# GpSimd's row gathers wait for landing at every eighth one, and the relation layer sums into eight PSUM banks without filler matmuls

### What is the reference?

```python
# layer 1, run for the edges in both directions
xl = x @ W.T + b
msgs = xl[src]
agg = jax.ops.segment_sum(msgs, dst, num_segments=num_nodes)
cnt = jax.ops.segment_sum(jnp.ones((src.shape[0],), x.dtype), dst, num_segments=num_nodes)
return agg / jnp.maximum(cnt, 1.0)[:, None]
...
# layer 2
hW = jnp.einsum('nd,rde->rne', h, weight)
msg = hW[edge_type, src]
m = jax.ops.segment_sum(msg, dst, num_segments=num_nodes)
deg = jnp.maximum(jax.ops.segment_sum(jnp.ones_like(dst, dtype=h.dtype), dst, num_segments=num_nodes), 1.0)[:, None]
return h @ sl_w.T + sl_b + m / deg
```

### Which lines change?

Ahead of gathers 8, 16, 24, ... of layers 1 and 2, counted through all three passes, GpSimd waits until the gather just before has landed. Layer 2's sums use all eight PSUM banks, that is four runs of four sums in place of three, and the three filler matmuls after each slot are gone.

```diff
 def gather_ahead(pool, m, to, table, index):
         if m >= HELD and m % AT_ONCE == 0:
             pool.wait_ge(agg_done, RING + SLOTS + m - HELD + AT_ONCE)
+        if m % GROUP == 0 and m > 0:
+            pool.wait_ge(*row_landed(m - 1))
         nc.gpsimd.indirect_dma_start(to, None, table,
                                      bass.IndirectOffsetOnAxis(index, 0)).then_inc(row_landed(m)[0], 16)
...
-    EDGE_PLAN, REL_PLAN = ((4, 5, 6, 7), 2, KHW), ((2, 3, 4, 5, 6, 7), 4, D)
+    EDGE_PLAN, REL_PLAN = ((4, 5, 6, 7), 2, KHW), (range(8), 4, D)
...
             m = 2 * SLOTS + n
             pe.wait_ge(*row_landed(m))
             aggregate_run(pe, n, 3 * SLOTS, l2_rows[:, m % HELD, 0:D], REL_PLAN)
-            keep_warm(psum[:, 0, :], 3)
```

### What did one profiled run look like?

How to read it: one execution, slowest core, us unless ns; L and a number is a source line. 1 busy time by engine, 2 the same in 40 slices (tenths; PEclk the granted TensorE clock), 3 DMA queues, 4 the chain that set the end, 5 groups by cost and what they waited for, 6 DMA issues and landing times. The chain is left out here.

```text
span 7969.2 us, 88694 instructions
## 1 busy us (share of the span) xinstructions
PE 6339.1 (80%) x26606; PEld 3759.7 (47%) x26606; DVE 5228.0 (66%) x11418; ACT 1233.8 (15%) x2942; POOL 4520.5 (57%) x4616
## 2 busy tenths in 40 slices
PE   1379999999647777788888799999999867777773
PEld 1136666666433333344444444444444445555552
DVE  8788999999966666644444444444444477777777
ACT  0022222222200000000000055500000032222221
POOL 1005555555367777777777611177777546666660
PEclk9999999999865566589888799999999989999997
DMA  0156666666633333354444544433333544444453
GB/s 8 62 206 175 177 179 177 179 177 179 173 112 97 96 99 98 100 125 132 131 131 132 129 159 162 161 108 103 102 101 102 110 147 114 117 117 114 114 112 98
DMA packets 451680, 1018.75 MB, mean 128 GB/s; under 512 B 122952, under 2 KB 212486, under 8 KB 444573
## 3 DMA queue, kind: packets, MB, share of 16 engines
q0 software_dynamic: 240960, 702.53, 32.3%
q1 hardware_dynamic: 210269, 310.65, 11.8%
HBM read 851.98 MB, written 160.61 MB: 127 GB/s over the span
## 5 line engine op out<-in xcount | busy, mean ns | idle before, releaser
L809 PE MATMUL psum<-rows,oh 128*128 128x257 f32 (+1 forms) x5280 | 2046.6, 491 | 556.2 <-DMA rows<-h_tab,src_i 200.1
L809 PEld LDWEIGHTS psum<-rows,oh 128*128 128x128 f32 x5280 | 1035.7, 228 | 1507.6 <-issue 900.4
L732 POOL DMA_INDIRECT rows<-qv_tab,src_i x880 | 840.3, 955 | 1210.7 <-SPq L2747 546.3
L818 DVE TENSOR_TENSOR acc<-acc,psum 128x257 f32 (+1 forms) x1760 | 741.9, 422 | 1096.2 <-PE psum L809 968.9
L1301 POOL DMA_INDIRECT rows<-xh_tab,src_i x880 | 868.8, 987 | 574.0 <-PE psum L1381 262.3
L751 POOL DMA_INDIRECT rows<-h_tab,src_i x880 | 909.2, 1033 | 291.2 <-issue 246.8
L751 POOL DMA_INDIRECT rows<-h_tab,wts x880 | 874.3, 994 | 268.1 <-issue 250.1
L751 POOL DMA_INDIRECT rows<-hw_tab,rel_i x880 | 864.2, 982 | 283.7 <-issue 267.7
L838 PE MATMUL psum<-ident,ones 128*128 128x512 bf16 x3730 | 1021.4, 380 | 0.0
L818 DVE TENSOR_TENSOR kh<-kh,psum 128x257 f32 x880 | 371.3, 422 | 639.2 <-PE psum L809 602.1
L1381 PE MATMUL psum<-rows,oh 128*128 128x272 f32 x1760 | 602.3, 460 | 197.6 <-issue 196.3
(11 more groups left out here) (413 smaller groups left out, 8703.6 us busy)
## 6 DMA issues: line engine op xcount, KB each, us to landing
wts<-hots SPq DMA_DIRECT2D x220, 256.0 KB
hw_tab<-acc SPq DMA_DIRECT2D x50, 1024.0 KB, 4.1
rows<-part_tab SPq DMA_DIRECT2D x50, 512.0 KB, 5.5
hots<-oh SPq DMA_DIRECT2D x74, 256.0 KB, 2.7
rows<-qv_tab,src_i POOLq DMA_INDIRECT x880, 3.7
rows<-h_tab,src_i POOLq DMA_INDIRECT x880, 2.8
rows<-h_tab,wts POOLq DMA_INDIRECT x880, 2.8
rows<-hw_tab,rel_i POOLq DMA_INDIRECT x880, 2.8
```

The costliest lines, as they stand in the source:

```text
L732: nc.gpsimd.indirect_dma_start(rows[:, b, 0:width], None, table, bass.IndirectOffsetOnAxis(index, 0)).then_inc(ring[b], 16)
L809: mm = nc.tensor.matmul(slot_bank(n, plan), oh[:, n % RING // GROUP, n % GROUP], row, start=True, stop=True)
L818: nc.vector.tensor_tensor(to, to, slot_bank(n, plan), ALU.add).then_inc(acc_done, 1)
```

### How fast was the old version?

| what | value |
|---|---|
| time, median of 3 runs | 7992.34 us (7989.09 to 7994.11) |
| the profiled execution's own time, its span | 7971.32 us, 7969.2 us |
| granted TensorE clock over the span | 0.895 |
| busy: PE / DVE / ACT / POOL | 80% / 66% / 15% / 57% |
| first gather of the three passes starts at | 2233.6, 3410.8 and 5188.9 us |
| last gather of the three passes starts at | 3409.6, 4552.0 and 6319.9 us |

### Did it help?

New time over old: 1.0898, so slower.

The changed kernel took 8707.54 us (median of 8 runs, 8700.13 to 8711.62) against 7990.72 us (median of 8, 7977.83 to 7994.43) for the kernel before. The ratio is 1.0898 with a 95% interval of 1.0887 to 1.091: slower by 717 us. The profiled execution has a span of 8695.4 us at a mean granted clock of 0.799, which is 726.2 us more than the 7969.2 us before.

A forecast was written before the change was run, and what follows sets the result against it. GpSimd's own issuing was taken to bound all three passes. From 7992 us, plus 576 for the waits, minus 40 hidden in older waits, plus 20 for TensorE delays, it forecast about 8550 us, range 8470 to 8660 us.

The forecast's parts named there:

- the price of one wait: GpSimd's gather path: next gather starts 0.2 us after a 2.8 us landing, costing 1.75 us a wait, 576 us for 329.
- hidden in waits that the first pass had anyway: First pass: about 40 us of the new waits fall into waits GpSimd already had there, so 40 us come off.
- the forecast's 20: Second pass: thinner work may lower TensorE's clock and let it delay GpSimd now and then, put at 20 us.
- gathers drawn out less: All three passes: gather time beyond 946 ns, some 140 us, may vanish; claimed only within the case for about 7950 us.
- The fillers and the banks: Layer 2: TensorE needs 1.19 us a slot at 1.2 GHz, under 1.47 us, so neither was worth time on the path.
- The strongest rival of the forecast: Gather passes: drained queue lands sooner, waits at most 0.3 us (99 us), about 7950 us; no separate chance, faster overall 3%.

### Why the direction was right and the time too low

The forecast was 8550 us, with a range of 8470 to 8660 us; measured were 8708 us, 717 us more than before where 558 were forecast.

**The main cause: GpSimd bounds the gather passes, and an ordinary one of the 329 new waits leaves it idle for about 2.56 us instead of 0.30.** The 2.56 us is read in layer 2's pass, 269.3 us over 105 waits. Three passes of 880 gathers are paced by the engine that issues them, at about 1.25 us each. A wait for the landing of the newest gather stops this engine for the rest of the flight and until it has started again. With the waits added to the kernel before and nothing else changed it took 8720 us, ratio 1.093 (1.0912 to 1.0948); with the other half of the change alone, eight banks and no fillers, 7983 us, ratio 1.0005 (0.9995 to 1.0014). The 24 row buffers were no help: buffers let the issuer run ahead of its consumers, and here the issuer itself stood still.

**The step that failed: the price of one wait.** The forecast took the flight from the trace (2.8 us, right) and said that the next gather starts 0.2 us after the landing, so a wait costs 2.8 + 0.2 - 1.25 = 1.75 us. The 0.2 us had no row behind it. In the trace of the changed kernel, TensorE begins with the awaited rows 2.82 us after the gather's start and GpSimd only 0.64 us later still; start to start it is 3.5 us, and a wait costs 2.56 - 0.30 = 2.26 us. Over 329 waits that is 744 us instead of 576, and this term alone would have moved the forecast from 8550 to 8718 us. That 8718 lies so near the measured 8708 us is in part luck, as the other misses in the table below nearly cancel. That the 3.5 us belong to the awaited gather, and not to emptying the queue, is shown by moving the wait. With each wait moved to the gather issued 1.25 us earlier, while a younger one was still in flight, the idle time at a wait of layer 2 fell to 1.33 us, with 3.49 us from start to start in the wait read there, and the kernel took 8241 us. With it moved to the third gather back most waits were met when they were reached (47 of 329 still left GpSimd idle) and the kernel took 8023 us. The clock is ruled out by the run with the waits alone: at 0.93 instead of 0.54 in layer 2's pass, landings ended 289.6 us of GpSimd's idle time instead of 286.1.

Of the 0.7 us after the landing, 0.30 us is the gap of issue that stands ahead of every gather. What the other 0.4 us is, the runs do not say.

**The whole sum, from the two profiled executions.** The forecast is beside it.

| term | forecast, us | measured, us |
|---|---|---|
| 329 waits, 1.75 each against 2.26 | 576 | 744 |
| hidden in waits that the first pass had anyway | -40 | about 0 |
| longer waits in the padded slots at the ends of the passes | 0 | about 30 |
| rest of GpSimd's idle time; the forecast's 20 was for TensorE delaying GpSimd in the second pass | 20 | about 24 |
| gathers drawn out less | 0 | -60 |
| starts and the stages between and behind the passes | 0 | -12 |
| sum | 556 | 726 |

The first four measured terms are the 798 us by which GpSimd's idle time before the gathers grew; the 744 takes every wait at layer 2's 2.26 us, and the 30 and the 24 are a division of what is left, not measured apart. The 24 does not bear out the forecast's 20. In the second pass 96 waits ended with a landing, and TensorE is named for 43.7 us of idle time in 47 stretches; 13 ordinary waits of 2.56 us and 34 usual gaps of 0.30 us already make 43.5 us, so no delay by TensorE is left to see. The medians of the timed runs differ by 717 us and not 726.

**Hiding in older waits: wrong.** The forecast counted 40 us of the first pass as idle time into which the new waits would fall. The gathers of that pass in the kernel before, by source line:

```profile
  issue: 246.8, 810
  DVE rows L2011: 23.4, 1
  PE psum L809: 21.0, 69
```

23.4 us was one wait at the start of the pass, which stayed at 23.2 us after the change. The 21.0 us put down to TensorE are 69 gaps of 0.30 us, no longer than the usual gap between two gathers. So behind its first gather the pass had no wait in which a new one could have hidden.

**The fillers and the banks: right, as far as it was measured.** The forecast held that TensorE at the 1.2 GHz level needs 1.19 us for a slot's pair of matmuls, less than the time between two gathers, so that neither fillers nor banks were worth anything. Without fillers, with eight banks and without the waits the clock in layer 2's pass fell from 1.00 to 0.58, GpSimd's idle time did not change (283.7 us), and the kernel took 7983 against 7981 us. The two were changed together, so this is their joint worth.

**The padded slots: missed.** In the last two dozen slots of a pass all indices name one row, and landings fall behind. In the kernel before, the time from start to landing of layer 2's gathers from 6290 to 6320 us was:

```profile
DMA to landing us min/median/max: 4.7/7.8/13.4
```

In the kernel after, GpSimd waits at these places for the whole backlog. The timeline there:

```profile
7006.68 0.94 POOL L753 DMA_INDIRECT rows<-hw_tab,rel_i  x1 [4.02 <-DMA rows<-hw_tab,rel_i]
...
7022.73 0.94 POOL L753 DMA_INDIRECT rows<-hw_tab,rel_i  x1 [6.36 <-DMA rows<-hw_tab,rel_i]
...
7038.93 0.94 POOL L753 DMA_INDIRECT rows<-hw_tab,rel_i  x1 [6.51 <-DMA rows<-hw_tab,rel_i]
```

Against 2.56 us at an ordinary wait these three cost 9.2 us more, in one of the three passes. Whether the repeated row is what slows the landings was not tried.

**The gathers drawn out: a gain that the forecast named only as part of its rival.** Most gathers take 946 ns, and one that starts while VectorE makes a one-hot block took longer in the two cases below. They are from the kernel before and from the one with the wait for the third gather back, on the timeline:

```profile
5700.68 1.22 DVE L778 TENSOR_TENSOR oh<-iota_row,dl 128x1024 f32<-128x1024 f32 x1
5700.77 1.95 POOL L751 DMA_INDIRECT rows<-hw_tab,rel_i  x1 [0.30 <-issue]
```

```profile
5508.01 1.22 DVE L780 TENSOR_TENSOR oh<-iota_row,dl 128x1024 f32<-128x1024 f32 x1
5508.74 1.30 POOL L753 DMA_INDIRECT rows<-hw_tab,rel_i  x1 [0.30 <-issue]
```

Both gathers end 0.8 us after the one-hot block does (5702.72 against 5701.90, 5510.04 against 5509.23). In layer 2's pass of the changed kernel the block often falls into GpSimd's wait and draws out nothing, as at 6310.75 us, where the last gather had begun at 6310.20 and the next began at 6313.66; over the three passes the busy time of the gathers fell by 60 us, from 2647.7 to 2587.6. The Trainium skill, page "SBUF — State Buffer", section "SBUF: two separate sides", says that VectorE holds the port pair that it shares with GpSimd while it runs an operation in a 2-port mode, so that GpSimd cannot write descriptors. The trace agrees in that both gathers go on until 0.8 us after the block's end; no run here shows the port itself, or in which mode the one-hot block runs.

The strongest rival of the forecast, landings so cheap that the waits cost at most 0.3 us each and no gather drawn out any more, is ruled out: the median flight in layer 2's pass went only from 2.8 to 2.7 us. It put the drawn-out part of the gathers at 140 us over the three passes; 2647.7 us less 2640 times 946 ns is 150 us, and 60 of them went.

### What carries over to other kernels?

Before putting a wait on the engine that paces a stage, ask whether the thing waited for is older than its flight plus the engine's restart: here, in layer 2's pass, a wait for the newest gather cost 2.26 us, for the one before it 1.03 us, and for the third back nothing in most cases. Price a wait from start to start, from rows in which the same engine really waited; the flight time alone leaves out the restart, some 0.7 of the 3.5 us here. Before counting idle time as room for new waits, divide it by its count: gaps of 0.30 us are room for nothing. On an engine with slack, filler matmuls can be worth nothing: without them, and with two more banks, the clock in layer 2's pass fell from 1.00 to 0.58 and the kernel's time stayed (7983 against 7981 us).

### What was not expected of the hardware?

In the wait read on the timeline GpSimd begins its next gather 0.64 us after TensorE has begun on the same landed rows. A single gather's flight is not constant in the middle of a pass either: the median is 2.8 us and the longest, in a stretch of layer 2's pass without padded slots, 4.8 us (with the wait for the third gather back). In layer 2's padded slots the median in the kernel before was 7.8 us. Two gathers that started under a one-hot block both ended 0.8 us after the block did, though they had started at different points of it: 0.09 us behind the block's start (1.95 us long) or 0.73 us (1.30 us long).
